# The eight block-diagonal writes of a block issued from ScalarE's queue in place of SyncE's

### Which function is being tuned?

```python
x0 = e
x1 = einsum('bid,bjd,ijh->bhd', x0, x0, W0.reshape(39, 39, 128))
x2 = einsum('bid,bjd,ijh->bhd', x0, x1, W1.reshape(39, 128, 128))
z  = concatenate([x1, x2], axis=1).sum(-1)            # 512 x 256
h  = relu(concatenate([z, dense_ctx], 1) @ W_top1 + b_top1)
h  = relu(h @ W_top2 + b_top2)
y  = h @ W_top3                                       # 512 x 1
```

### Which lines change?

The eight transfers keep their shapes, their semaphores and their waits. They leave SyncE's program and are issued by ScalarE, at step 1.3 of block k, for block k itself. In ScalarE's order that is between the high parts of tiles 0 and 1 (steps 0.6 and 1.6), before the copy of the preceding block's `sums` (step 9.1 - 7 = 2.1).

```diff
--- before.py
+++ after.py
@@ -72,7 +72,7 @@
 
 STEPS = TILES
 TENSOR = dict(columns=-0.5, tile=(2.3, 3.3, 4.3, 5.3, 6.3, 7.3, 8.3), x1=9.7, dot=(11.6, 11.8, 12.1, 12.6))
-SCALAR = dict(columns=-0.2, high=(0.6, 1.6, 2.6, 3.6, 4.6, 5.6, 6.6), sums=9.1, x1=10.1,
+SCALAR = dict(columns=-0.2, place=1.3, high=(0.6, 1.6, 2.6, 3.6, 4.6, 5.6, 6.6), sums=9.1, x1=10.1,
               dot=(12.0, 12.5, 13.1, 13.5))
 VECTOR = dict(product=(0.0, 0.9, 1.9, 2.9, 3.9, 4.9, 5.9), low=(1.2, 2.2, 3.2, 4.2, 5.2, 6.2, 7.2), columns=0.3, x1=10.7)
 
@@ -280,25 +280,10 @@
                     sp.dma_start(wt3_sb[:], wt3).then_inc(tower_in, 16)
                     sp.dma_start(bt2_sb[:], bt2).then_inc(tower_in, 16)
 
-            def place_columns(k):
-                if k == 0:
-                    sp.wait_ge(zeroed, 3)
-                sp.wait_ge(ring_low, low_no["columns", k] + 1)
-                if k >= 2:
-
-                    sp.wait_ge(ring_full, ring_no["dot", k - 2, SUBS - 1] + 1)
-                for b in range(SUB):
-                    sp.dma_start(diag[DIM * b:DIM * b + DIM, k % 2, b, :, :, :].bitcast(F32),
-                                 columns[DIM * b:DIM * b + DIM, k % 2, :, :, :].bitcast(F32))\
-                        .then_inc(diag_in[k % 2], 16)
-
             for k in range(BLOCKS):
                 turn_fields(k)
-                if k:
-                    place_columns(k - 1)
                 load_pairs(k)
                 load_weights(k)
-            place_columns(BLOCKS - 1)
 
             sp.wait_ge(last_y, 1)
             sp.dma_start(out.rearrange("b o -> o b"), y[:]).then_inc(stored, 16)
@@ -397,6 +382,18 @@
                     act.wait_ge(diag_in[k % 2], 16 * SUB * (k // 2))
                 nc.scalar.copy(columns[:, k % 2, :, 0, 0:FIELDS], by_sub(ring[n % NRING])[:, :, 0:FIELDS])\
                     .then_inc(ring_drained, 1)
+
+            def place_columns(k):
+                if k == 0:
+                    act.wait_ge(zeroed, 3)
+                act.wait_ge(ring_low, low_no["columns", k] + 1)
+                if k >= 2:
+
+                    act.wait_ge(ring_full, ring_no["dot", k - 2, SUBS - 1] + 1)
+                for b in range(SUB):
+                    nc.scalar.dma_start(diag[DIM * b:DIM * b + DIM, k % 2, b, :, :, :].bitcast(F32),
+                                 columns[DIM * b:DIM * b + DIM, k % 2, :, :, :].bitcast(F32))\
+                        .then_inc(diag_in[k % 2], 16)
 
             def high(k, t):
                 m = TILES * k + t
@@ -459,7 +456,7 @@
 
             store_dense()
             for what in act_order:
-                {"columns": store_columns, "high": high, "sums": store_x1, "x1": store_turned,
+                {"columns": store_columns, "place": place_columns, "high": high, "sums": store_x1, "x1": store_turned,
                  "dot": store_dots, "tower": tower_step}[what[0]](*what[1:])
 
             tower_step(GROUPS - 1, 0)
```

### Where does the old version spend its time?

The page is one execution under the profiler, slowest core; times in us unless marked ns, Lnnn a source line. Parts: engine busy times, 40 slices in busy tenths (PEclk is TensorE's granted clock), DMA queues, the critical chain, the costliest instruction groups (busy, mean ns, idle before and its releaser), DMA issues.

```text
span 324.0 us, 3833 instructions
## 1 busy us (share of the span) xinstructions
PE 215.8 (67%) x1132; PEld 178.6 (55%) x1132; DVE 165.3 (51%) x267; ACT 133.9 (41%) x252; POOL 160.9 (50%) x164
## 2 busy tenths in 40 slices
PE   0705238029176656986799297887684969797797
PEld 0304136018055535975686286776563868685695
DVE  1807247028065655674579265655665647584000
ACT  0404117006136352745357345364654454555302
POOL 5777777720577247846774777277727500000000
PEclk9999758756759595999699879799799797999989
DMA  5038279657282838383737383737474736350000
GB/s 134 6 81 253 45 197 271 144 152 189 62 228 62 226 67 232 76 221 93 204 96 202 94 198 102 193 103 192 106 187 114 181 108 177 109 172 3 0 2 0
DMA packets 61562, 42.78 MB, mean 132 GB/s; under 512 B 38811, under 2 KB 44187, under 8 KB 61542
## 3 DMA queue, kind: packets, MB, share of 16 engines
q1 hardware_dynamic: 56422, 41.22, 45.9%
q0 software_dynamic: 5120, 1.32, 5.0%
HBM read 37.92 MB, written 1.97 MB: 123 GB/s over the span
## 4 chain that ended last, share of the span: by engine, by line
SPq 56%; PE 22%; DMA 8%; issue 6%; POOL 6%; ACT 2%; DVE 0%
SPq L291 22%; SPq L263 19%; PE tower L547 7%; POOL gathered L315 6%; DMA turned<-fields 5%; SPq L250 4%; SPq L260 4%; SPq L249 3%; PE sums L517 3%; PE sums L519 2%; PE sums L518 2%; DMA gathered<-table,rows 2%; SPq L267 2%; SPq L277 1%; ACT dots L432 1%
## 5 line engine op out<-in xcount | busy, mean ns | idle before, releaser
L315 POOL DMA_INDIRECT gathered<-table,rows x160 | 160.7, 1005 | 95.2 <-DMA fields<-gathered 46.9
L345 DVE TENSOR_TENSOR prod<-first,second 117x512 f32<-117x512 f32 x112 | 77.4, 691 | 90.5 <-DMA second<-fields 74.4
L353 DVE TENSOR_TENSOR prod_lo<-prod,prod_hi 117x512 fp32r<-117x512 f32 x112 | 77.2, 689 | 14.6 <-ACT prod_hi L408 14.3
L408 ACT CAST prod_hi<-prod 117x512 fp32r<-117x512 f32 x112 | 70.0, 626 | 29.2 <-DVE prod L345 27.4
L502 PE MATMUL ring<-ident_f,turned 39*128 39x39 f32 x64 | 8.4, 267 | 85.5 <-DMA turned<-fields 85.5
L517 PE MATMUL sums<-prod_hi,w_hi 117*128 117x512 f32 x112 | 58.1, 519 | 6.8 <-DVE prod_lo L353 6.5
L502 PEld LDWEIGHTS ring<-ident_f,turned 39*128 39x128 f32 x64 | 6.4, 170 | 92.0 <-DMA turned<-fields 91.7
L547 PE MATMUL tower<-dots,w_sb 128*128 128x128 f32 x312 | 53.6, 305 | 0.0
L547 PEld LDWEIGHTS tower<-dots,w_sb 128*128 128x128 f32 x312 | 50.4, 217 | 4.8
L518 PE MATMUL sums<-prod_lo,w_hi 117*128 117x512 f32 x112 | 50.4, 450 | 0.0
L519 PE MATMUL sums<-prod_hi,w_lo 117*128 117x512 f32 x112 | 50.3, 449 | 0.0
(11 more groups left out here) (77 smaller groups left out, 144.2 us busy)
## 6 DMA issues: line engine op xcount, KB each, us to landing
second<-fields SPq DMA_DIRECT2D x112, 234.0 KB
first<-fields SPq DMA_DIRECT2D x16, 234.0 KB
gathered<-table,rows POOLq DMA_INDIRECT x160
diag<-columns SPq DMA_DIRECT2D x128, 20.0 KB
fields<-gathered SPq DMA_DIRECT2D x16, 80.0 KB, 4.5
turned<-fields SPq DMA_DIRECT2D x16, 78.0 KB
wt_sb<-wt SPq DMA_DIRECT2D x2, 512.0 KB, 5.3
fields<-gathered SPq DMA_DIRECT2D x16, 40.0 KB, 5.2
```

Source lines behind the costliest of these rows:

```text
L315: pool.indirect_dma_start(gathered[:, k % NGATHER, q, :], None, table, bass.IndirectOffsetOnAxis(ap=rows[:, k, q:q + 1], axis=0)).then_inc ...
L345: nc.vector.tensor_tensor(prod[:, m % NPROD, :], first[:, k % 2, :], second[:, k % 2, t, :], ALU.mult)\
L353: nc.vector.tensor_tensor(prod_lo[:, m % NPART, :], prod[:, m % NPROD, :], prod_hi[:, m % NPART, :], ALU.subtract).then_inc(lo_ready, 1)
L408: nc.scalar.copy(prod_hi[:, m % NPART, :], prod[:, m % NPROD, :]).then_inc(hi_ready, 1)
```

### What were the times without the change?

| what | value |
|---|---|
| median of 3 runs | 330.57 us (328.31 to 330.83) |
| profiled execution, own time | 325.8 us, span 324.0 us |
| busy, TensorE / VectorE / ScalarE / GpSimd | 215.8 / 165.3 / 133.9 / 160.9 us |
| mean granted TensorE clock | 0.863 of full |
| SyncE's queue in the chain that ended last | 56% of the span |
| of which the diagonal writes (L291) | 22% of the span |
| bytes moved | 42.78 MB, mean 132 GB/s |

### Faster or slower?

Slower: a run takes 3.9% more time than it did.

The changed kernel takes 342.13 us (median of 10 runs, 337.73 to 343.28) against 328.06 us of the kernel before, timed beside it (326.05 to 330.83). The ratio is 1.0388, 95% interval 1.0336 to 1.0441: slower by about 4%. (Ratios here are those of the fast executions, since some executions of the same kernel run slower at a lower granted clock; the plain quotient of the two medians is 1.043.) The profiled execution has a span of 336.9 us against 324.0.

What follows compares the result with a forecast made beforehand. The prediction took SyncE's queue as the bound before and a loop through ScalarE's 5 to 6 us pause after: 330.6 + 14 lost in steady blocks - 9 regained at the start, about 336 us, 8 times in 10 between 312 and 353.

Steps and rivals of the forecast that it cites:

- SyncE's queue sets the pace before: SyncE's queue: block loads start 15.6 us apart, 6.2 us of that the eight diagonal writes; the change leaves about 9.4.
- The issue costs as much on ScalarE: ScalarE's order: issuing the eight diagonal writes there takes about as long as on SyncE, 5 to 6 us in one piece.
- A plain block: Steady block without a group's weight products: VectorE's 10.6 us, plus 4, plus 1 for handovers, a period of 15.6 us.
- The loop: Behind ScalarE's pause wait tile 1's high part, for VectorE, and the preceding block's `sums` copy, for TensorE; period 15.6 us.
- the steady stretch: Eleven steady blocks, half with weight products: about 17.2 against 15.9 us a block, 14 us lost.
- The start gives back 8 to 10 us: First three blocks, 62.5 us before, partly waiting behind the diagonal writes: expected to take 8 to 10 us less.
- The way to the faster side: Rival: buffered tiles keep TensorE and VectorE working through ScalarE's pause; ends near 308 us; faster by over 1%: 0.35.
- the floor: In the faster case, the block period falls to GpSimd's and TensorE's pace, about 14.5 us.

### Why was the prediction nearly right, and where its size failed?

The forecast was 336 us, between 312 and 353, with a chance of 0.50 that it would be slower by over 1%. Measured were 342.13 us and a ratio of 1.0388. The direction and the mechanism were right; the change was forecast at 5.4 us (from 330.6) and measured at 14.1 (from 328.06), so the total came closer than the sum behind it. The main cause of the loss is ScalarE's pause: issuing eight writes in a row stops its computing for 5 to 6 us a block (88.5 us in all), in front of a high part that VectorE needs and of the copy of sums that TensorE needs. TensorE's wait for that copy went from 0.7 to 55.5 us. The same pause, added to the kernel before with SyncE left as it was, made 347.56 us; the same eight writes, issued from ScalarE at eight steps of its order (two of them next to each other) instead of in a row, made 289.32 us.

**SyncE's queue sets the pace before, and 6.2 us of its 15.6 us are these writes.** Right. With the writes issued by nobody from block 2 on the kernel took 285.24 us. With SyncE relieved and ScalarE not stopped it took 289.32 us, though all bytes were moved. The Trainium skill, DMA: Bandwidth & Descriptors, section Issuing engines are not separate DMA queues, says that using several issuing engines saves only the sequencer's time, "which is usually small relative to the DMA itself". The first half fits: nothing but issue time was moved. The second half does not fit these writes of 20 KB: their packets took 2.8% of the time of the 16 DMA engines in the changed kernel, about 9.4 us of all sixteen together as an estimate from its span, while 128 issues at a median of 0.61 us took 78 us of a sequencer. In a kernel paced by one queue that time was worth 12%.

**The issue costs as much on ScalarE, 5 to 6 us in one piece.** Right: 5.0 to 6.1 us in the timeline.

**A plain block comes to 15.6 us, one with a group's weight products to 18 to 19, 17.2 on average against 15.9.** The loop was the right one, its price too small, and the split between blocks wrong. The ten blocks between the copies of sums of block 4 and of block 14 took 17.76 us on average against 15.65, so 2.1 us a block were lost instead of 1.3, and the steady stretch cost 21.1 us instead of 14. The six blocks with 24 or more weight products took 17.0 us in the mean, less than forecast; the two with about 15 of them took 17.0 and 16.3, more than 15.6. The term that the sum left out is the close of a group. Its tower steps need ScalarE and TensorE in turn and queue behind the pause: TensorE waited 5.5 us for the first of them, where it had waited 0.8. Two such blocks, which hold no weight products, took 20.7 and 21.8 us against 14.5 and 18.1 before, 9.9 us in all. With the eight writes still in one piece but issued behind that copy and its transposes, they took 18.2 and 14.4. That the tower steps cause the excess is read from these times; no run takes them out.

**The start gives back 8 to 10 us.** Right: block 4 copies its sums 8.8 us earlier.

**The way to the faster side: the pause is short or hidden, about 308 us.** It did not happen in the changed kernel, because the other engines have less work in store than the pause is long: in the one at 204.81 us, 5.1 us long, VectorE ran out after 2.0 us and TensorE after 3.6. With the writes spread it does happen, and goes further than the 308 us: a block takes 13.6 us and not the 14.5 that I took as the floor at GpSimd's and TensorE's pace. No measurement gave that floor: in the kernel before TensorE was busy 57.5 us in five blocks, 11.5 a block. I had also taken issue time as ScalarE's working time; single issues run beside its casts.

One part stays open. TensorE's granted clock was lower in the ten steady blocks, and its busy time higher for the same work. The windows of before and of after over these ten blocks (start:end, length, busy us of PE, PEld, DVE, ACT, POOL, granted clock, DMA share, GB/s):
```profile
129.34:285.87 156.53, 123.57 (x713) 106.58 (x712) 96.49 (x160) 80.44 (x151) 82.25 (x80) 0.91 0.57 147
```
```profile
120.56:298.16 177.60, 134.16 (x718) 114.90 (x718) 98.33 (x162) 79.75 (x153) 80.24 (x79) 0.87 0.52 132
```
The clock was 0.91 of full before, 0.87 after, and 0.94 with the writes spread. Behind two pauses of the kernel after (the one at 204.81 and one at 241.88 us), the 4 us from TensorE's first transpose on look like this:
```profile
211.10:215.10 4.00, 3.93 (x27) 3.67 (x28) 4.00 (x8) 2.32 (x6) 3.39 (x3) 1.00 0.10 12
248.83:252.83 4.00, 4.00 (x12) 3.42 (x13) 3.62 (x7) 2.35 (x5) 0.00 (x0) 0.50 0.34 44
```
Behind the first, in which TensorE was idle for 2.79 us, it had the full clock, 2.4 GHz, and its four transposes took 0.66 us. Behind the second, idle for 4.18 us, it had the lower of its two levels, 0.50 or 1.2 GHz, and they took 1.12. From block 4 to block 14 they took 1.05 to 1.12 us in nine of eleven blocks, and 0.60 us in every one of these blocks before. So up to 10.6 us (134.16 less 123.57) of the loss may come through slower matmuls after the pauses and not through the waits themselves. No run separates the two; both go away with the pause.

### What carries over to other kernels?

Before moving transfers from a full queue to a computing engine, ask what stands behind them in that engine's order and how many microseconds of work its consumers hold in store: here 2.0 and 3.6 us against a pause of 5.1. Put single issues between compute operations of about their own length instead of a run of issues: here that turned a loss of 4% into a gain of 12%, with the same eight writes. When a freed engine's share of the chain turns up under another engine's name with the same size (22% to 20%), the cost was moved and not removed.

### What did the runs show of the hardware that was not expected?

- With the writes spread, a transfer's issue on ScalarE's queue overlapped the operation that the engine was executing: issue 150.61 to 151.13, inside the cast 150.54 to 151.16, with the next copy at 151.16. Two issues in a row left the engine idle for 0.69 us, eight in a row for 5.07.
- A single issue was shorter than one in a row of eight: median 514 ns over 128 spread issues, 612 ns over 128 in one piece.
- Issues on two queues did not slow each other visibly. In the kernel before with ScalarE's copies added, runs of eight started side by side on both queues six times between 179 and 286 us: they took 5.3 to 6.2 us on SyncE and 5.0 to 5.8 on ScalarE. Alone, eight took 5.1 to 7.0 us on SyncE in the kernel before and 5.0 to 6.1 on ScalarE in the changed kernel.
